# Moving the levels of three feed-forward blocks into the last attention rounds, and sharing the last rounding work, in a one-core decoder layer

### Which function is being tuned?

```
x = x + self_attention(layernorm(x))                     # 2048 tokens, 256 wide, causal
x = x + cross_attention(layernorm(x), ctx, ctx, mask)    # 1601 keys, 16 heads of 16
x = x + ffn(layernorm(x))

def ffn(x):                                              # hidden width 1024
    h = bit_linear(x, w1)          # x rounded to 8-bit levels per token, w1 to -1, 0, 1
    h = silu(depthwise_conv1d(h, conv_w, conv_b))        # 3 taps along the tokens
    return bit_linear(h, w2)       # h again rounded to levels per token

def act_quant(x):
    scale = 127 / clip(max(abs(x), over the row), 1e-5)
    return clip(round(x * scale), -128, 127) / scale
```

### What was edited?

1. Round 14 instead of round 15 takes the moments, variances and normalisation of the first three blocks. In round 15, at steps 8, 9 and 11, PE transposes their levels in six groups of eight 128x128 pieces and DVE copies them into xT, which now lies in memory kept for both stages. Two of the six banks that held round 15's scores are given to this, so four are left.
2. The residual, moments and variances of the last block move from the end of cross-attention into the feed-forward, where they run ahead of DVE's unit 0; its normalisation stands behind the side taps of unit 1, and its level transposes and copies at step 5 of the unit loop (before: eight tiles ahead of unit 0, eight at step 2).
3. In the last token block (units 16 to 23) and the two units ahead of it, DVE takes work of others: it rounds units 14 and 15 in one instruction each, and multiplies and rounds units 19 to 23, reading the scales from PSUM; POOL and ACT keep 16 to 18. PE spreads the last block's scales twice, once for each reader.
4. The last block's output matmuls run slice by slice over all four tiles, each slice as soon as its own levels are there; before, pair by pair once all levels were there.

```diff
+HALF = TILES // 2
+LT_STEPS = {8: (0, 1), 9: (2, 3), 11: (4, 5)}
...
+def turned_levels(parts, xT, m):
+
+    if m < 4:
+        part, tiles, chunks = m // CH, range(HALF), range(m % CH, m % CH + 1)
+    else:
+        part, tiles, chunks = m % 2, range(HALF + QT * (m // 2 - 2), HALF + QT * (m // 2 - 1)), range(CH)
...
-        last_banks = [m_ps[i] for i in range(MB) if i != out_bank] + s_ps
+        spare = [m_ps[i] for i in range(MB) if i != out_bank]
+        lt_banks, last_banks = spare[0:2], spare[2:] + s_ps
...
-            for b in range(EARLY):
-                quantiser.finish(pool, b, splits.q_all[:, b * QT:(b + 1) * QT, :])
-            residual(ROUNDS - 1)
+                if r == ROUNDS - 2:
+                    for b in range(EARLY):
+                        quantiser.finish(pool, b, splits.q_all[:, b * QT:(b + 1) * QT, :])
...
-                    if r == ROUNDS - 1 and k == EARLY_STEP + 2:
+                    if r == ROUNDS - 2 and k == STEPS - 1:
                         quantiser.roots(act, range(EARLY * QT), 1)
...
+                    if r == ROUNDS - 2 and k == STEPS - 1:
                         dve.wait_ge(quantiser.std_ready, 1)
                         for b in range(EARLY):
                             quantiser.normalise(dve, b, splits.q_all[:, b * QT:(b + 1) * QT, :])
...
+                    if r == ROUNDS - 1 and k in LT_STEPS:
+                        for m in LT_STEPS[k]:
+                            pe.wait_ge(quantiser.levels_ready, 2 if m < 4 else EARLY)
+                            if m >= 2:
+                                pe.wait_ge(cross.lt_copied, m - 1)
+                            turn_levels(nc, lt_banks[m % 2][:], turned_levels(quantiser.parts, cross.xT, m)[0], ident_h).then_inc(cross.lt_full, 1)
...
+FINAL = UNIT_COUNT - FT
+LAST_LEVELS = 5
+ON_VECTOR = (FINAL - 2, FINAL - 1) + tuple(range(FINAL + 3, UNIT_COUNT))
...
+            def last_outputs():
+                first = BLOCKS[NB - 1][0] // P
+                pe.wait_ge(y_read, first)
+                for f in range(FT):
...
+                    for tile in range(first, TILES):
+                        n, t = divmod(tile, 2)
+                        last = nc.tensor.matmul(y_ps[n % 2][:, t * D:(t + 1) * D], levels2[:, f, tile * P:(tile + 1) * P], w2q[:, f, :],
+                                                start=f == 0 and t == 0, stop=f == FT - 1 and t == 1, skip_group_check=True)
...
             pe.wait_ge(cross.edges, 2)
-            levels_up(0)
             hidden(0)
             hidden(1)
             for i in range(UNIT_COUNT + FT + 10):
-                if i == 2:
-                    levels_up(1)
                 if 0 <= i - 2 < UNIT_COUNT:
                     peaks_up(i - 2)
+                if i == LAST_LEVELS:
+                    last_levels()
...
+            def final_levels():
+                a, e = BLOCKS[NB - 1]
+                dve.wait_ge(quant_full, NB)
+                mine = [j - FINAL for j in ON_VECTOR if j >= FINAL]
+                for n, f in enumerate(mine):
+                    nc.vector.tensor_tensor(act_out[:, f, a:e], act_out[:, f, a:e], t_ps[:, 0:e - a], ALU.mult).then_inc(scaled_last, 1)
+                    dve.wait_ge(scaled_last, n + 1)
+                    nc.vector.tensor_scalar(levels2[:, f, a:e], act_out[:, f, a:e], ROUND, ROUND, ALU.add, ALU.subtract).then_inc(levels2_dve, 1)
+
+            heads.inverse(dve, ROUNDS - 1)
+            for t in range(QT):
+                heads.moments(dve, (QB - 1) * QT + t, ROUNDS)
+            dve.wait_ge(quantiser.moments_done, TILES)
             quantiser.variances(last_tiles)
...
             for i in range(UNIT_COUNT + FT + 10):
                 if i < UNIT_COUNT:
                     sides(i)
-                if i == 2:
-                    copy_levels(1, 1)
-                    copy_levels(1, 3)
+                if i == 1:
+                    dve.wait_ge(quantiser.std_ready, 2)
+                    quantiser.normalise(dve, QB - 1, normed[:])
+                if i == LAST_LEVELS:
+                    for m in (6, 7):
+                        dve.wait_ge(lt_full, m + 1)
+                        copy_levels(nc, y_ps[m % 2][:], turned_levels(quantiser.parts, xT, m)[1]).then_inc(lt_copied, 1)
                 if 0 <= i - 2 < UNIT_COUNT:
                     largest(i - 2)
                 b, k = divmod(i - FT, FT)
                 if 0 <= b < NB and k == 2:
                     peaks(b)
+                if i - FT - 6 in ON_VECTOR and i - FT - 6 < FINAL:
+                    round_levels(i - FT - 6)
+                if i - FT - 6 == FINAL - 1:
+                    final_levels()
                 b, k = divmod(i - 2 * FT - 6, FT)
                 if 0 <= b < NB and 2 * k * P < BLOCKS[b][1] - BLOCKS[b][0]:
                     residual(BLOCKS[b][0] // (2 * P) + k)
```

More of the change, by code:

```diff
@@ L98, with __init__ @@
 class CrossState:
-    def __init__(self, nc, area, sem):
+    def __init__(self, nc, area, late, sem):
+        self.out_sb = late.place("out_sb", [P, BANK])
+        self.total_inv = late.place("xtotal_inv", [P, QT, HG])
+        self.normal = late.place("normal", [P, QT, HG, W])
+        self.xT = [late.place(f"xT{part}", [P, CH, T + 2], FP16) for part in range(2)]
+        self.out_read = sem("out_read")
+        self.total_ready = sem("total_ready")
+        self.normal_ready = sem("normal_ready")
+        self.x2_ready = sem("x2_ready")
+        self.edges = sem("edges_clear")
+        self.lt_full = sem("lt_full")
+        self.lt_copied = sem("lt_copied")
         self.feats_at = area.at
@@ L137, in build @@
         KEPT = 24 * 1024
+        LATE = 2 * 8224 + 2048 + 64 + 1024
         kept = Map(nc, top - KEPT, top)
@@ L169, in build @@
                x, ctx_in, mask, wa, wx, bx, cw, cb, cos, sin, cw_sb, cb_sb)
-        cross_attention(nc, cross, cross_area.copy_from_here(top - KEPT), x_sb, quantiser, preload, stats, ident, ident_h, ones_f, sem, v_steps,
-                        w1, w2, w1q, w2q, wmean, wmean_inv)
-        feed_forward(nc, area.copy_from_here(top - KEPT), x_sb, out, ident, ident_h, w1q, w2q, cw_sb, cb_sb, quantiser, preload, sem, v_steps)
+        cw_ready = sem("cw_ready")
+        cross_attention(nc, cross, cross_area.copy_from_here(top - KEPT - LATE), x_sb, quantiser, preload, stats, ident, ident_h, ones_f, sem, v_steps,
+                        w1, w2, w1q, w2q, wmean, wmean_inv, cw_sb, cw_scaled, cw_ready)
+        feed_forward(nc, area.copy_from_here(top - KEPT - LATE), cross, x_sb, out, stats, ident, ident_h, w1q, w2q, cb_sb, cw_scaled, cw_ready,
+                     quantiser, preload, sem, v_steps)
 QT = BANK // P
@@ L1134, with turn_levels, copy_levels, __init__ @@
 EARLY = QB - 1
-EARLY_STEP = OUT_STEP + 1
+HALF = TILES // 2
[5 more added lines that the diff above has]
+        part, tiles, chunks = m % 2, range(HALF + QT * (m // 2 - 2), HALF + QT * (m // 2 - 1)), range(CH)
+    sources = [parts[part][:, t, c * P:(c + 1) * P] for c in chunks for t in tiles]
+    return sources, xT[part][:, chunks.start:chunks.stop, 1 + tiles.start * P:1 + tiles.stop * P]
+def turn_levels(nc, bank, sources, ident_h):
+    for n, source in enumerate(sources):
+        last = nc.tensor.transpose(bank.bitcast(FP16)[:, n * P:(n + 1) * P], source, ident_h[:])
+    return last
+def copy_levels(nc, bank, target):
+    return nc.vector.tensor_copy(target, bank.bitcast(FP16).rearrange("p (c n) -> p c n", c=target.shape[1]))
+class LastHeads:
+    def __init__(self, nc, cross, x_sb, stats, moments_done):
+        self.nc, self.cross, self.x_sb, self.stats, self.moments_done = nc, cross, x_sb, stats, moments_done
+        self.view = cross.out_sb[:].rearrange("p (t h w) -> p t h w", t=QT, h=HG)
+    def residual(self, pool, r):
+        nc, cross = self.nc, self.cross
+        qb, g = divmod(r, GROUPS)
+        pool.wait_ge(cross.total_ready, r + 1)
+        pool.wait_ge(cross.out_read, r + 1)
+        inverse = cross.total_inv[:].rearrange("p t (h a) -> p t h a", a=1).to_broadcast([P, QT, HG, W])
+        nc.gpsimd.tensor_tensor(cross.normal[:], self.view[:, :, :, 0:W], inverse, ALU.mult).then_inc(cross.normal_ready, 1)
+        pool.wait_ge(cross.normal_ready, r + 1)
+        heads = self.x_sb[:, qb * QT:(qb + 1) * QT, g * HG * W:(g + 1) * HG * W]
+        nc.gpsimd.tensor_tensor(heads, heads, cross.normal[:].rearrange("p t h w -> p t (h w)"), ALU.add).then_inc(cross.x2_ready, 1)
+    def inverse(self, dve, r):
+        dve.wait_ge(self.cross.out_read, r + 1)
+        if r:
+            dve.wait_ge(self.cross.normal_ready, r)
+        self.nc.vector.reciprocal(self.cross.total_inv[:], self.view[:, :, :, W]).then_inc(self.cross.total_ready, 1)
+    def moments(self, dve, tile, r):
+        dve.wait_ge(self.cross.x2_ready, r)
+        self.nc.vector.bn_stats(self.stats[:, tile, :], self.x_sb[:, tile, :]).then_inc(self.moments_done, 1)
 class QuerySplits:
@@ L1160, in split, with cross_attention @@
```

(91 more changed lines are left out.)

46 lines of the change are left out of this document (11 added, 35 removed).

### What did one profiled run look like?

How to read it: one execution, slowest core, us unless ns; L and a number is a source line. 1 busy time by engine, 2 the same in 40 slices (tenths; PEclk the granted TensorE clock), 3 DMA queues, 4 the chain that set the end, 5 groups by cost and what they waited for, 6 DMA issues and landing times. The chain is left out here.

```text
span 934.5 us, 17985 instructions
## 1 busy us (share of the span) xinstructions
PE 837.5 (90%) x7082; PEld 374.7 (40%) x7082; DVE 718.8 (77%) x1370; ACT 651.8 (70%) x1171; POOL 200.1 (21%) x269
## 2 busy tenths in 40 slices
PE   8989889999788899999999999999999998757665
PEld 5555656556455323232322232223222322135443
DVE  3756754644344789999999999999999993769972
ACT  1223534213222799999999999999999999846786
POOL 2421333000000001033223322331001000540664
PEclk9999999999998899999999999999999999879997
DMA  8000000000000200000000000000000000000002
GB/s 290 24 23 0 2 1 1 1 1 0 1 1 1 91 2 1 2 2 2 2 2 2 2 1 2 2 2 1 2 2 2 2 2 2 1 1 0 1 17 74
DMA packets 8994, 13.30 MB, mean 14 GB/s; under 512 B 1037, under 2 KB 7118, under 8 KB 8654
## 3 DMA queue, kind: packets, MB, share of 16 engines
q1 hardware_dynamic: 8910, 12.15, 3.8%
HBM read 9.92 MB, written 2.10 MB: 13 GB/s over the span
## 5 line engine op out<-in xcount | busy, mean ns | idle before, releaser
L1325 ACT ACTIVATE xprobs<-xs_ps 128x512 f32<-128x512 f32 x805 | 428.3, 597 | 26.1 <-PE xs_ps L1466 12.8
L1353 DVE TENSOR_REDUCE part_max<-m_ps 128x1 f32<-128x512 f32 x704 | 426.9, 681 | 12.8 <-PE m_ps L1442 10.8
L1477 PE MATMUL xo_ps<-xprobs,values_sb 128*32 128x256 f32 (+1 forms) x3328 | 268.8, 394 | 15.6 <-ACT outT L1301 6.8
L1466 PE MATMUL xs_ps<-q_feats,key_feats 52*128 52x512 f16 x805 | 241.7, 384 | 5.4 <-ACT xprobs L1325 3.9
L1442 PE MATMUL m_ps<-key_feats,q_feats 50*128 50x512 f16 x704 | 215.4, 383 | 0.0
L1477 PEld LDWEIGHTS xo_ps<-xprobs,values_sb 128*32 128x32 f32 (+1 forms) x3328 | 67.5, 108 | 153.5 <-ACT xprobs L1325 129.2
L1466 PEld LDWEIGHTS xs_ps<-q_feats,key_feats 52*128 52x128 f16 x805 | 53.3, 94 | 174.3 <-ACT xprobs L1325 140.1
L533 ACT ACTIVATE probsT<-tp 128x512 f32<-128x512 f32 (+3 forms) x43 | 23.4, 544 | 134.9 <-PE tp L940 134.9
L954 PE MATMUL o_ps<-v_sb,probsT 128*128 128x256 f32 x302 | 79.9, 392 | 3.6 <-DVE x_sb L776 3.4
L954 PEld LDWEIGHTS o_ps<-v_sb,probsT 128*128 128x128 f32 x302 | 53.6, 192 | 15.5 <-issue 7.0
L1235 POOL TENSOR_TENSOR normal<-out_sb,xtotal_inv 128x256 f32<-128x256 f32 x16 | 9.9, 619 | 212.9 <-DVE xtotal_inv L1370 212.9
(11 more groups left out here) (254 smaller groups left out, 1073.0 us busy)
## 6 DMA issues: line engine op xcount, KB each, us to landing
out_dram<-x_sb SPq DMA_DIRECT2D x8, 256.0 KB, 2.1
x_sb<-x_dram SPq DMA_DIRECT2D x3, 512.0 KB, 10.4
cos_sb<-cos_dram SPq DMA_DIRECT2D x4, 256.0 KB, 5.0
sin_sb<-sin_dram SPq DMA_DIRECT2D x4, 256.0 KB, 5.5
ctx_sb<-ctx_in_dram SPq DMA_DIRECT2D x1, 1024.0 KB
q_feats<-max_rows SPq DMA_DIRECT2D x64, 2.0 KB
w1f<-w_dram SPq DMA_DIRECT2D x1, 1024.0 KB, 4.9
w2f<-w_dram SPq DMA_DIRECT2D x1, 1024.0 KB, 7.0
```

Source lines behind the costliest of these rows:

```text
L1325: nc.scalar.activation(probs[n % 2][0:keys, h, :], score_bank(r, k, h)[0:keys, :], ACT.Exp, scale=1.0 / GAIN).then_inc(exps_done, 1)
L1353: nc.vector.tensor_reduce(parts[:, t, h, c:c + 1], bank[:], AX.X, ALU.max).then_inc(max_read, 1)
L1466: nc.tensor.matmul(score_bank(r, k, h)[0:keys, :], key_feats[half, (r % GROUPS * HG + h) // 2, k * P:k * P + keys], q_feats[r % GROUPS][ha ...
L1477: last = nc.tensor.matmul(o_ps[h * 32:(h + 1) * 32, cols], values_sb[0:keys, k, g * HG + h, :], probs[n % 2][0:keys, h, cols], start=k == ...
```

### What were the times without the change?

| what | value |
|---|---|
| time, median of 3 runs | 935.28 us (934.45 to 936.8) |
| the profiled execution: its own time, its span | 936.29 us, 934.5 us |
| PE busy in the span | 837.5 us (90%) |
| DVE busy | 718.8 us (77%) |
| ACT busy | 651.8 us (70%) |
| POOL busy | 200.1 us (21%) |
| mean granted clock of PE, 1.0 being full | 0.974 |

### Faster or slower?

New time over old: 0.9948, so faster.

The kernel after takes 930.88 us (median of 5, 930.48 to 933.25) against 935.66 us (median of 5): ratio 0.9948, 95% interval 0.9936 to 0.9961, so 4.8 us or 0.5% faster. The profiled execution took 930.88 us with a span of 928.9 us.

The account below looks back on a forecast made before the run. The prediction took a handover as the bound: after the last attention round TensorE lacks feed-forward input until eight tiles' levels are transposed. 935.3 - 6 (start) - 2 (end) gave about 927.5 us, range 924 to 931.5.

Parts of the forecast that it names:

- 6 net at the start of the feed-forward: Feed-forward start: unit 3's tap 7.3 us earlier, two level copies giving 1.4 us back, net 6 us gained.
- 1 us paid in the last attention round: Round 15: 48 extra transposes and two lost score banks were taken to cost the round 1 us.
- 2 at its end: Feed-forward end: sharing cuts ScalarE's 12.0 us from quantiser copy to last levels; 2 us gained, not more.
- forecast near 822 us: Feed-forward start: hidden(0) starts once ScalarE has copied the output and loaded its table, near 822 instead of 828.39 us.
- forecast 838: Feed-forward, unit 3: the tap that stood at 845.41 us was put at about 838.
- 7.3: Feed-forward start: gain from the tap moving from 845.41 to about 838 us, before the level copies' cost.
- the last block's normalisation between units 0 and 2: Feed-forward start: the last block's residual, moments and normalisation still stand on VectorE, now between units 0 and 2.
- forecast 1.4: Unit 5: two level copies of 0.71 us enter the steady stretch, 1.4 us given back.
- The wait feared for late levels: Rounds 14 or 15: in-order TensorE stalls on GpSimd's levels at steps 8 to 11; part of some 11 us losses.
- a way to end slower: Stall in round 14 or 15, lowered clock at hidden units, VectorE's end queue: 938 us; slower by over 0.3%, chance 0.04.
- DVE's queue: Kernel end: two roundings and five multiply-and-round pairs precede reading the second block's outputs, delaying the last matmuls; 2 us gained.

### Why was the prediction right in direction and too large in size?

The forecast was 927.5 us, a gain of 8 us: 6 net at the start of the feed-forward, after 1 us paid in the last attention round, and 2 at its end. The kernel gained 4.8. The main cause of the gain is the one forecast: the feed-forward no longer waits for the level transposes after the last attention round. From round 15's output copy to the first spread of feed-forward scales it took 44.36 us instead of 50.36. A kernel with the levels turned in round 15, but with the end of the kernel before, ran at 0.9954 (0.9941 to 0.9967) of the time before, 4.3 us of the 4.8 that the whole change gained. The 6 forecast must be compared with 3.7 us, for of these 6.0 us the last attention round took 2.3 back; of the 2 at the end 0.6 came.

- Right: the first hidden matmuls begin as soon as the output copy and the table load are over (forecast near 822 us, seen at 822.24), and the side tap of unit 3 comes at 837.65 (forecast 838). Part of that closeness is luck: this execution was 1.31 us ahead in untouched code, and the round cost 1.3 us more than forecast. From the output copy the tap comes 17.97 us later, before 26.63: 8.7 us gained, where the forecast had 7.3 plus the 1 for the round. The two taps, in the kernel before and the kernel after, and the row of DVE's later wait:

```profile
845.33 1.01 DVE L1739 SCALAR_TENSOR_TENSOR conv<-h_ps,cw_scaled,conv 128x768 f32<-128x768 f32 x1
```

```profile
837.65 1.01 DVE L1793 SCALAR_TENSOR_TENSOR conv<-h_ps,cw_scaled,conv 128x768 f32<-128x768 f32 x1
...
841.06 0.96 DVE L1800 TENSOR_REDUCE part_peak<-t_ps 128x6 f32<-128x768 f32 x1 [1.34 <-PE t_ps L1668]
```

- Right: the last block's normalisation between units 0 and 2 costs DVE no more than it did before (4.8 us in both), and the two level copies at unit 5 cost 1.20 us (forecast 1.4). Put ahead of unit 0 instead, the normalisation left DVE idle for 1.95 us waiting for unit 2, and the stretch grew by 0.8 us; the readiness of the levels holds the other 5.2 of the 6.0 us.
- Too small: the forecast allowed the last attention round 1 us for 48 transposes and two lost score banks. From the last row-max reduction of round 14 to the output copy it took 46.56 us instead of 44.27, 2.3 us more. The wait feared for late levels did not happen: three bursts of 16 transposes, 1.07 us each, left ACT's exponentials waiting 0.86, 0.72 and 0.88 us. That spreading the transposes over more steps would help was not tried.
- Missed: the lowered clock of PE behind unit 3's tap. The forecast named it only as a way to end slower and put it at nothing in the sum. After 4.62 us without work during the normalisation PE ran at half its clock, eight hidden matmuls taking 2.72 us where they take 1.46 at the full one, and DVE waited 1.34 us before unit 4. The 8.7 us at the tap, less this wait and the 1.20 us of copies, make about the 6.0 of the stretch. The first 16 hidden matmuls also ran on a lowered clock, 4.44 us instead of 2.78, at almost no cost: DVE was busy with the last block's moments until 825.96 and began its first tap at 826.08.
- Too large: the 2 us for the shared end, which the forecast took without working them out from rows. It argued by DVE's queue and let PE's 32 matmuls follow at full speed; in the profile the stretch from the last spread of scales to the last residual shrank by 0.6 us, from 18.85 to 18.26. The step that failed is the speed of the second block's output matmuls. PE had stood idle 2.22 us before the last scales' transposes, its granted clock was 0.50 (1.2 GHz of 2.4) for almost 10 us from the last spread on, and with ACT's load gone these matmuls were what the end waited for. In the kernel before the clock was 0.50 for 10 us at the same place, hidden under ACT's rounding. With 17 matmuls added in PE's idle places, whose result nobody reads, the clock was 1.00 and the stretch 16.69 us; with the residuals of the second block also drawn forward in DVE's program, 15.17; drawn forward at the lowered clock, 18.20, almost no gain. So DVE's queue was a limit, as forecast, but one hidden beneath the clock. The shared end alone, on the kernel before, gained 1.8 us (0.9969 to 0.9993), with that stretch at 16.68 us and a mean clock of 0.90.

Per stretch the sum is +2.3 - 6.0 - 0.6 = -4.3 us, near the -4.8 measured. The two halves alone gained 4.3 and 1.8 us, together 6.1; with intervals of over 1 us to either side, these runs do not tell that sum from 4.8. What stays open is why the shorter end does not show in the whole time: the kernels with unread matmuls had it in their traces, and times of 930.88 and 930.89 us, which cannot be told from the changed kernel's 930.88. PE's mean granted clock was 0.978 to 0.980 in all six executions with the unread matmuls alone and 0.973 to 0.978 in the five of the changed kernel, so it was higher in the timed executions too; where in the span is not shown. In the two profiled executions 1.5 us were lost again between the first and the second spread; whether that is so in the other executions is not shown.

The Trainium skill, in "TensorE: Matmul & The Clock Gate", section "Part 1: The HAM clock gate (the "warmup" mystery)", says that the array's clock is either 1.2 or 2.4 GHz and that how busy the engine has been sets which. The traces agree on the two levels: one-microsecond slices of the end of the changed kernel read 0.50 or 1.00, and 0.79 and 0.59 only in the two in which the clock changed. That the engine's share of busy time decides is not shown here: after one and the same idle time either clock was met, as the last section tells.

### What carries over to other kernels?

Work moved into an engine's idle time in an earlier stage is paid in bursts: look at how long one burst holds the engine against the lead of its readers (1.07 us of transposes against four score banks cost 0.7 to 0.9 us each time), not at the engine's share of busy time. When a queue is lightened, name what the end waits for next before booking the gain: here ACT's rounding, 12 us from the last scales to the last levels, gave way to output matmuls at half clock, and beneath them lay DVE's program order. A wait that is hidden by another shows no gain when it alone is removed, so remove both before calling it harmless.

### What did the runs show of the hardware that was not expected?

- The same program over the same idle time met either clock. Before the first spread's transposes PE is idle for 2.97 us in all eight profiled executions. In five the clock stayed at 1.00: in the kernel after, the six transposes and the next eight hidden matmuls took 0.87 and 1.30 us. In three it was lowered (0.58 over these matmuls in the kernel with the levels turned in round 15 and the old end): there they took 1.54 and 2.14 us, and the stretch between the first two spreads was 25.45 us instead of 23.95. The chain of waits of the kernel after, then of the one with the old end:

```profile
864.66 0.87 PE t_ps L1676 x6
865.53 1.30 PE h_ps L1656 x8
```

```profile
865.35 1.54 PE t_ps L1674 x6
866.90 2.14 PE h_ps L1654 x8
```

- DVE's rounding takes much longer beside POOL's multiplications, its own multiplication does not. In the kernel after, one rounding of 512 columns took 0.43 us while POOL was idle and 1.30 and 0.78 us when POOL's multiplications ran beside it; DVE's multiplication by the scales in PSUM took 0.67 to 0.69 us either way. The timeline, rows of DVE and POOL:

```profile
910.43 0.43 DVE L1834 TENSOR_SCALAR levels<-act_out 128x512 bf16<-128x512 f32 x1
910.77 0.68 DVE L1832 TENSOR_TENSOR act_out<-act_out,t_ps 128x512 f32<-128x512 f32 x1
...
911.24 4.09 POOL L1785 TENSOR_TENSOR act_out<-act_out,quant_bc 128x512 f32<-128x512 f32 x3 [6.54 <-ACT quant_bc L1749]
911.49 1.30 DVE L1834 TENSOR_SCALAR levels<-act_out 128x512 bf16<-128x512 f32 x1
...
912.71 0.68 DVE L1832 TENSOR_TENSOR act_out<-act_out,t_ps 128x512 f32<-128x512 f32 x1
913.42 0.78 DVE L1834 TENSOR_SCALAR levels<-act_out 128x512 bf16<-128x512 f32 x1
```

The Trainium skill, in "SBUF — State Buffer", section "SBUF: two separate sides", says that POOL and certain DVE instructions (those in a two-port mode, or with two inputs in SBUF) need the same pair of ports, and that whichever starts first holds it for the whole instruction while the other is blocked. The rows fit: the rounding of 1.30 us is 0.87 us longer than alone, and about 1.1 us were left of POOL's multiplication when it began (an estimate, from 4.09 us for three). Which mode the rounding runs in no row shows.
